# The transposed reads of a second layer norm moved to another DMA queue, and a ternary quantiser with one scratch buffer in place of two

## The diff under test

The 32 transposed reads of `xn2T` leave ScalarE's program, where they stood behind all four windows of the second norm, and stand at the end of SyncE's program, each window behind its own `x2ws`; the waits for all `wetbs` and for `x1ts[3]` are dropped there. In the quantiser the two signs of every eighth used two scratch places in turn; they now use one, so ScalarE waits for the addition before it (`tern` at q, was q - 1). The loop over the last four exponentials is written out, with the same instructions in the same order.

```diff
--- before.py
+++ after.py
@@ -211,7 +211,15 @@
             for b in range(3 if n_wb > 3 else n_wb, n_wb):
                 wet_xbar(b)
 
-
+        if level >= 5:
+            for w in range(4):
+                if w == 0 and level >= 4:
+                    sync.wait_ge(sems["agg"], 24)
+                sync.wait_ge(x2ws[w], 16)
+                for cc in range(8):
+                    src = bass.AP(xn2_d, 512 * w * C + 128 * cc, [[C, 512], [1, 128]])
+                    sync.dma_start(xn2T[:, cc * T + 512 * w: cc * T + 512 * (w + 1)],
+                                   src, transpose=True).then_inc(xnts[w], 16)
 
 
 
@@ -316,10 +324,9 @@
         vector.drain().then_inc(sems["bcv"], 1)
         for q in range(8):
             vector.wait_ge(sems["tch"], q + 1)
-            o_ = (q % 2) * C
-            vector.tensor_tensor(wtern[:, q * C:(q + 1) * C], wet[:, o_:o_ + C],
-                                 wet[:, WET_ROWS_PAD + o_:WET_ROWS_PAD + o_ + C],
-                                 ALU.add).then_inc(sems["tern"], 1)
+            vector.tensor_tensor(wtern[:, q * C:(q + 1) * C], wet[:, 0:C],
+                                 wet[:, WET_ROWS_PAD:WET_ROWS_PAD + C], ALU.add).then_inc(sems["tern"], 1)
+
         vector.wait_ge(sems["ldx2"], 16)
         for i in range(8, NT):
             stats_tile(vector, xs[:, i * C:i * C + 512], xs[:, i * C + 512:(i + 1) * C], 1 + i, 128)
@@ -436,11 +443,10 @@
         scalar.sem_inc(sems["scell"], 1)
         scalar.wait_ge(sems["bcv"], 1)
         for q in range(8):
-            if q > 1:
-                scalar.wait_ge(sems["tern"], q - 1)
-            o_ = (q % 2) * C
-            scalar.sign(wet[:, o_:o_ + C], wTf[:, q * C:(q + 1) * C], bias=cstb[:, 4:5])
-            scalar.sign(wet[:, WET_ROWS_PAD + o_:WET_ROWS_PAD + o_ + C], wTf[:, q * C:(q + 1) * C],
+            if q > 0:
+                scalar.wait_ge(sems["tern"], q)
+            scalar.sign(wet[:, 0:C], wTf[:, q * C:(q + 1) * C], bias=cstb[:, 4:5])
+            scalar.sign(wet[:, WET_ROWS_PAD:WET_ROWS_PAD + C], wTf[:, q * C:(q + 1) * C],
                         bias=cstb[:, 0:1]).then_inc(sems["tch"], 1)
 
         wpbanks_s = [ps_wp[0], ps_wp[1], ps_ff[0], ps_ff[1]]
@@ -519,10 +525,14 @@
                     win_read(nextp)
                     nextp += 1
         if level >= 2:
-            for j in range(12, NT):
-                exp_act(j)
-                if level >= 3 and j % 2 == 1:
-                    stage_wr(j // 2)
+            exp_act(12)
+            exp_act(13)
+            if level >= 3:
+                stage_wr(6)
+            exp_act(14)
+            exp_act(15)
+            if level >= 3:
+                stage_wr(7)
         if level >= 3:
             while nextp < 16:
                 win_read(nextp)
@@ -554,18 +564,6 @@
                         bass.AP(xn2_d, 4 * w_ * 128 * C, [[C, 128], [128 * C, 4], [1, C]]),
                         bass.AP(xn2r, 0, [[4 * C, 128], [C, 4], [1, C]]),
                     ).then_inc(x2ws[w_], 16)
-            for w in range(4):
-                if w == 0:
-                    if level >= 4:
-                        scalar.wait_ge(sems["agg"], 24)
-                        for b_ in range(N_WB):
-                            scalar.wait_ge(wetbs[b_], 16)
-                    scalar.wait_ge(x1ts[3], 128)
-                scalar.wait_ge(x2ws[w], 16)
-                for cc in range(8):
-                    src = bass.AP(xn2_d, 512 * w * C + 128 * cc, [[C, 512], [1, 128]])
-                    scalar.dma_start(xn2T[:, cc * T + 512 * w: cc * T + 512 * (w + 1)],
-                                     src, transpose=True).then_inc(xnts[w], 16)
             if level >= 6:
                 for w in range(8):
                     scalar.wait_ge(sems["outs"], 4 * (w + 1))
```

## What the kernel has to compute

```python
def attn(x, w_lin):                      # a dynamic convolution, 16 heads, 31 taps
    w = softmax(einsum('btc,fc->btf', x, w_lin).reshape(B, T, 16, 31), -1)
    # out[t, head h] = sum over the last 31 positions s of w[t, h, tap] * x[s, head h]
    return out
def ffn(input, weight, alpha, bias):
    delta = 0.7 * mean(abs(weight))
    w_ternary = where(weight > delta, 1, where(weight < -delta, -1, 0))
    return einsum('bsd,od->bso', input, w_ternary * alpha) + bias
x = x + attn(layernorm(x), w_lin)
x = x + ffn(layernorm(x), weight, alpha, bias)
```

## Where the time went without the edit

| | |
|---|---|
| time, median of 3 runs | 440.49 us (438.55 to 441.12) |
| the profiled execution's own time | 439.58 us |
| its span (slowest core; all cores 426.0 to 438.0) | 438.0 us |
| PE busy | 160.5 us, 37% |
| DVE busy | 132.4 us, 30% |
| ACT busy | 70.7 us, 16% |
| first and last issue of `xn2T<-xn2d` (L567, 32 of them) | 336.8 and 378.1 us |

### One profiled run, no edit

The page is one execution under the profiler, slowest core; times in us unless marked ns, Lnnn a source line. Parts: engine busy times, 40 slices in busy tenths (PEclk is TensorE's granted clock), DMA queues, the critical chain, the costliest instruction groups (busy, mean ns, idle before and its releaser), DMA issues.

```text
span 438.0 us, 2988 instructions; the slowest of 8 cores (426.0 to 438.0 us)
## 1 busy us (share of the span) xinstructions
PE 160.5 (37%) x940; PEld 92.8 (21%) x940; DVE 132.4 (30%) x250; ACT 70.7 (16%) x78; POOL 5.8 (1%) x8
## 2 busy tenths in 40 slices
PE   0002107000006102500858805691000099379990
PEld 0000003000002000200358805681000033133340
DVE  1464736802002110220239642655000022033231
ACT  0006196211102210320110000003544000000000
POOL 5000000000000000000000000000000000000000
PEclk9999999755556655855775555555555589779997
DMA  7999840049995486556079999940234555642422
GB/s 205 283 261 300 321 82 16 0 96 207 131 273 107 97 213 134 118 150 141 11 145 177 232 186 180 200 87 0 96 140 148 108 97 105 170 192 97 178 110 97
DMA packets 85544, 64.53 MB, mean 147 GB/s; under 512 B 69008, under 2 KB 70032, under 8 KB 85528
## 3 DMA queue, kind: packets, MB, share of 16 engines
q10 hardware_dynamic: 33136, 48.31, 39.9%
q1 hardware_dynamic: 51288, 15.01, 20.7%
q0 software_dynamic: 1104, 1.02, 1.7%
HBM read 23.14 MB, written 25.40 MB: 111 GB/s over the span
## 4 chain that ended last, share of the span: by engine, by line
DMA 30%; SPq 17%; PE 17%; ACTq 13%; DVE 8%; ACT 7%; issue 3%; DVEq 2%; POOLq 1%
ACTq L567 9%; SPq L199 9%; SPq L207 8%; DMA wlTb<-wlT 8%; DMA stage<-wpad 7%; DMA xn1d<-xn 5%; PE ps_wp L605 4%; DMA wet<-stage 3%; DMA xn2d<-xn2r 3%; PE ps_at L632 3%; ACT xn2r L548 2%; DMA xn1T<-xn1d 2%; PE ps_ff L655 2%; PE ps_ff L657 2%; PE ps_wp L655 2%
## 5 line engine op out<-in xcount | busy, mean ns | idle before, releaser
L605 PE MATMUL ps_wp<-wlTb,xn1T 128*128 128x496 bf16 x64 | 22.4, 529 | 128.9 <-DMA xn1T<-xn1d 128.9
L632 PE MATMUL ps_at<-wins,wet 128*64 128x64 bf16 x512 | 51.3, 305 | 27.8 <-DMA wet<-stage 19.7
L632 PEld LDWEIGHTS ps_at<-wins,wet 128*64 128x64 bf16 x512 | 50.6, 216 | 28.7 <-issue 28.7
L655 PE MATMUL ps_ff<-wtern,xn2T 128*128 128x512 bf16 x64 | 26.7, 416 | 61.0 <-DMA xn2T<-xn2d 51.8
L337 DVE TENSOR_REDUCE sumc<-wpad 128x16 f32<-128x496 bf16 x16 | 10.7, 669 | 116.6 <-ACT wpad L461 116.5
L605 PEld LDWEIGHTS ps_wp<-wlTb,xn1T 128*128 128x128 bf16 x64 | 8.0, 130 | 142.8 <-issue 141.2
L384 DVE TENSOR_TENSOR outst<-ps_ff,xs 128x512 f32<-128x512 f32 x16 | 10.3, 686 | 70.7 <-PE ps_ff L659 52.7
L347 DVE TENSOR_TENSOR xs<-ps_at,xs 128x1024 f32<-128x1024 f32 x16 | 19.6, 1223 | 27.4 <-PE ps_at L632 27.4
L137 DVE BATCH_NORM_STATS2 statsw<-xs 128x6 f32<-128x512 f32 x32 | 22.0, 687 | 16.0 <-DMA xs<-x 14.5
L657 PE MATMUL ps_ff<-wtern,xn2T 128*128 128x512 bf16 x64 | 26.4, 412 | 0.0
L548 ACT ACTIVATE xn2r<-xs,scn,scr 128x1024 bf16<-128x1024 f32 x16 | 18.6, 1231 | 37.5 <-DVEq L370 25.1
(11 more groups left out here) (86 smaller groups left out, 115.6 us busy)
## 6 DMA issues: line engine op xcount, KB each, us to landing
stage<-wpad ACTq DMA_DIRECT2D x16, 512.2 KB, 6.7
wins<-xn1d ACTq DMA_DIRECT2D x16, 512.0 KB, 13.1
out<-outst ACTq DMA_DIRECT2D x8, 1024.0 KB, 4.0
wTf<-wT ACTq DMA_DIRECT2D x1, 4096.0 KB, 38.9
xs<-x ACTq DMA_DIRECT2D x1, 4096.0 KB, 50.1
xn2d<-xn2r ACTq DMA_DIRECT2D x4, 1024.0 KB, 4.4
xn1d<-xn ACTq DMA_DIRECT2D x3, 1024.0 KB, 6.1
xs<-x ACTq DMA_DIRECT2D x2, 1024.0 KB, 11.9
```

Of the source, the lines that this page charges most:

```text
L605: mm = tensor.matmul(pw[:, 0:F], xn1T[:, cc * T + i * 128:cc * T + (i + 1) * 128], wlTb[:, cc * F:(cc + 1) * F], start=(cc == 0), stop=(cc ...
L632: mm = tensor.matmul(pa[64 * jj:64 * jj + 64, h * R:(h + 1) * R], lhsT, rhs, start=True, stop=True)
L655: tensor.matmul(fb[0][:], lhs, wtern[:, cc * C:cc * C + 512], start=(cc == 0), stop=False)
```

## Measured

Faster: a run takes 6.2% less time than it did.

The changed kernel takes 414.7 us (median of 10 runs) where the kernel before takes 441.1 (10 runs on the same chips), 26.4 us less. The ratio is 0.938, with a 95% interval of 0.934 to 0.943: 6.2% or 27 us faster. The forecast was 413, in a range of 406 to 421. The profiled execution took 413.9 us, with a span of 412.2 us on its slowest core, core 3 (all cores 400.9 to 412.2). The ratios leave out slow runs (in most of them one die lags behind the other), and this profiled execution is such a run, but a fast one of the same kernel, profiled later, has the same span of 412.2 us.

What follows compares the result with a forecast made beforehand. The end was taken to hang on TensorE's late start and stop in the last stage, and on the quantiser: 440.5 - 35 + 6 = 411.5, plus 1.5 us for shared DMA engines, gave 413 us, range 406 to 421.

Steps and rivals of the forecast that it cites:

- 33.5 us for the reads: Last stage: TensorE's matmuls end at 393 instead of 427.8, 35 us less, with 1.5 us added back for shared DMA engines.
- The first window can be read 24.4 us sooner: Last stage: window 0 readable at 312.40, not 336.82; with 12.65 us to first matmul, TensorE starts at 325.1, not 349.47.
- Sixteen tiles at 4.09 us and 2.5 us for the low clock: Last stage on TensorE: sixteen tiles take 65.5 us, plus an estimated 2.5 us for the low starting clock, ending at 393.
- Later windows come faster than four tiles use them up: Last stage: windows written every 9 us or so, read in 10 to 11 us, against 16.4 us per four tiles; no stop.
- The quantiser costs 0.9 us for each of seven of its eight turns: Quantiser: each addition (0.69 us) and two hand-overs of 0.10 us now stand between sign pairs; all 6 us count.
- 1.5 us for reads and stores on the same DMA engines: DMA engines: transposed reads share them with writes of the norm and output stores, adding 1.5 us.
- The other side: Last stage: reads and 1 MB stores collide, 25 us a window, TensorE starved, 445 us with quantiser's 6; chance of slower 0.02.

## Looking back

### Why the prediction was right

**The main cause.** The change is 27 us faster because it takes the 32 transposed reads of the second norm off ScalarE's queue. That gains in two ways, and a longer quantiser takes some of it back. On one chip the kernel before took 442.5 us, 406.7 us with the reads moved and the quantiser left with its two scratch places, and 413.2 us with the whole change. So the moved reads are worth 36 us, and the one scratch place costs 6.5. The quantiser's change alone, on another chip, took 449.1 us, 1.5% more than the kernel before there (interval 0.5% to 2.6%). The forecast had 33.5 us for the reads (35, less 1.5 for contention) and 6 for the quantiser: both mechanisms and both sizes were right, within what the runs can tell.

**Two gains, each shown by itself.** The reads start when their own window (four tiles of the norm) is in DRAM, and the stores of results no longer stand behind 42.5 us of issues, so `outst`, the buffer with room for four tiles of results, no longer fills up and stops TensorE. Measured from the kernel with only the quantiser changed (ratio 1.015):

| in the changed kernel | ratio to before | against 1.015 |
|---|---|---|
| reads held back, stores free | 0.988 (0.978 to 0.998) | 12 us less |
| reads early, stores held until the last read has landed | 0.978 (0.971 to 0.985) | 16 us less |
| both, the change | 0.938 (0.934 to 0.943) | 34 us less |

(One hundredth is 4.4 us.) Each of the two is real, and neither is the whole. Their sum, 28 us, is 6 us less than both together. Part of that comes from the trial with the stores held: TensorE's stop was 10.8 to 14.5 us over the cores there, 8.4 to 10.3 in the kernel before. On the slowest cores the first store was issued 32.9 us after the first matmul (30.0 before), because the reads, each window waiting for its own data, held their queue for 45.7 us (42.5 before), and because that trial waits until the last read has landed, another 1.6 us (the first matmul, 1.7 us further behind the first read, takes a part of it back). The rest is not settled: each ratio is uncertain by 2 to 5 us, and the four together by as much as the 6 us.

**Step by step:**

- *The first window can be read 24.4 us sooner; with 12.65 us from the first issue to the first matmul, TensorE starts that much sooner.* Right. The first read was issued 4.6 us after the first store of the norm was issued, and 28.9 us after it before: 24.3 us. The way from there to the first matmul took 13.70 us. The norm itself came 8.0 us later on the time axis of the slowest core, most of it from the quantiser, so that the first matmul came 15.2 us sooner (334.23, was 349.47).
- *Sixteen tiles at 4.09 us and 2.5 us for the low clock, 68 us in all, with no stop.* Right: 67.5 us from the first matmul (334.23) to the last of the chain (401.70), against 78.0 before, where TensorE stopped for 9.2 us and then ran at a granted clock of 0.53 for 3 us. The two numbers of the stage, a start 15.2 us sooner on the time axis and 10.5 us less to its end, are the whole 25.8 us between the two spans (438.0 and 412.2).
- *Later windows come faster than four tiles use them up.* Right. TensorE waits for a read once, although the 32 issues took 50.2 us with their waits for the windows (42.5 before). Room in `outst` is scarcer than the forecast had it: with the reads moved and two scratch places, TensorE waited for it for 0.3 us on one core of one profiled execution, and for 1.3 and 1.6 us on two cores of another.
- *The quantiser costs 0.9 us for each of seven of its eight turns, 6 us in all, and all of it counts.* Right, and a little small. A turn (two signs and an addition for an eighth of the weight) went from 2.08 to 3.08 us. The forecast had the addition (0.69) and two hand-overs (0.10 each), but not the 0.10 us by which a pair of signs used to begin before the one ahead of it had ended. That overlap is lost too. The eight additions take 7.4 us longer from the first to the last, and the kernel 6.5 us.
- *1.5 us for reads and stores on the same DMA engines.* Right in size: 1.05 us is what the first window took longer on the way to the first matmul. The rest of the contention lies where it holds nobody on the chain: on the slowest core the median landing of a read went from 2.8 to 3.8 us, that of a store of the norm from 4.4 to 5.6 us.
- *The other side: reads over twice as long, TensorE starved, 445 us.* It did not come. TensorE would starve only if a window took longer than the 16.4 us of its four tiles, and it never waited for a window but the first.

The Trainium skill, "DMA: Bandwidth & Descriptors", section "Issuing engines are not separate DMA queues", says that DMAs of all issuing engines run interleaved on the same 16 DMA engines, that starting them from several engines saves only the time a sequencer needs to start them, and that this is usually small beside the DMA itself. The traces agree with the first half as far as they go (the landings above became longer, not shorter). They do not agree with "small" here: an issue of a transposed read took 1.27 us, where the median read landed in 2.8 us, and the 32 of them held ScalarE's sequencer for 42.5 us in a row, and the stores that free `outst` for TensorE stood behind them.

The same page, section "Silent corruption: two transposing streams in flight at once", says that transposed reads from two queues must not be in flight together, and that the later stream has to wait for the earlier one to complete. The kernel before has such waits on ScalarE (for all `wetbs` and `x1ts[3]`); with all transposed reads on one queue they are not wanted, and the change drops them. No run here shows what the page describes.

### What to carry to other kernels

When a queue issues many slow-to-issue transfers, look at what stands behind them in that engine's program, not only at when the data arrive: here the stores stood there, the staging buffer filled up, and TensorE stopped for 8 to 10 us and came back at a granted clock of 0.53 for the next 3 us. Move such issues to a queue with nothing left to do, and let each wait for its own piece. A second scratch buffer that hides 0.7 us of another engine's work was worth 1.0 us a turn here, where the loop stands on the chain: without it two hand-overs of 0.10 us are added, and the 0.10 us by which neighbouring instructions overlap is lost.

### What the runs showed of the hardware

One thing I had not expected. In the profiled execution with the reads held back, TensorE ran for most of the last stage neither at 1.2 nor at 2.4 GHz on cores 4 to 7, all of one die. Two stretches of core 7:

```profile
342.00:350.00 8.00, 7.71 (x29) 3.00 (x30) 1.29 (x2) 0.00 (x0) 0.00 (x0) 0.82 0.47 102
350.00:420.00 70.00, 70.00 (x257) 24.86 (x256) 18.05 (x28) 0.00 (x0) 0.00 (x0) 0.81 0.44 139
```

For 70 us the granted clock is 0.81, and 257 matmuls went through, 3.7 a us; with the stores held and the clock at 1.00 it was 169 in 38 us, 4.4 a us. On core 6 the clock was 0.81 from about 351 us on too, cores 4 and 5 fell from 1.00 to 0.81 at about 383 us of their own time axes, and cores 0 to 3, the other die, kept 1.00. The stage took 78 us on core 7 instead of 67. The Trainium skill, "TensorE: Matmul & The Clock Gate", section "Seeing it yourself", tells of a current limiter that takes a whole die to 13/16 of the clock, 1.95 GHz; 13/16 is 0.8125, and the trace agrees in the size and in that it is a whole die. It does not agree with the section's advice to count on that clock whenever all cores multiply densely: in the profiled execution of the changed kernel all eight cores were in the same stage with a granted clock of 1.00 (345 to 388 us of each core's axis, 186 to 192 matmuls). Why it came in the one run and not in the other is not shown.
